# Thirty written-out steps of a fused linear-attention kernel against a hardware loop of fifteen passes over two steps

## The chip, the core and the metric

The kernel runs on one core of a Trainium2 chip. The core has five engines that run their own instruction streams and meet only at semaphores: TensorE (PE; its weight loads are shown as PEld), VectorE (DVE), ScalarE (ACT), GpSimd (POOL) and SyncE (SP), which here only starts DMAs. The metric is the device time of one execution, in microseconds (us).

## The reference, cut to what matters

```python
x = L0_attn_x                                   # (16, 1024, 512) float32
x = x + _L0_attn_ref(_layernorm(x), Wq, bq, Wk, bk, Wv, bv, Wo, bo)
x = x + _L0_ffn_ref(_layernorm(x), gate_w, w1, b1, w2, b2)

def _linear_attn(...):                          # 16 heads of 32, phi = elu + 1
    qp, kp, v = phi(proj(Wq, bq)), phi(proj(Wk, bk)), proj(Wv, bv)
    def step(carry, inp):                       # over the 1024 positions
        kv = kv + einsum('bhd,bhe->bhde', kt, vt)
        ksum = ksum + kt
        return (kv, ksum), einsum('bhd,bhde->bhe', qt, kv) / (einsum('bhd,bhd->bh', qt, ksum)[..., None] + EPS)
    ...
    return out @ Wo.T + bo
```

The second line is a mixture of eight experts with a capacity: an expert that gets more tokens than the capacity is dropped for all of them. With these inputs no expert's count stays within the capacity, so the expert part adds nothing, and the kernel finds this out at run time and skips it.

## The kernel before, in words

The 16,384 tokens are cut into 32 blocks of 512, each of four tiles of 128. A sequence is two blocks long, so every second block starts from an empty attention state. `attention` is a software pipeline over the blocks: in one step the engines do the attention and the output projection of block t ("attn"), the projections Q, K and V of block t+1 ("proj"), and the layernorm and the transposes of block t+2 ("turn"). An object `Step(i, off, parts, base)` says which block a step is for. The function `run` calls an engine's `body` once for each step: first two steps that fill the pipeline, then the full steps (L426 and L427, 30 of them, t = 0 to 29), then two steps that empty it. Each of the five engines calls `run` with its own `body`, so five instruction streams are made from the same list of steps.

All order between the engines is by semaphores that only count up. PE writes its results into a ring of six PSUM banks; `free[bank]` is raised by the engine that has read a bank, `full[bank]` by PE. What value a step waits for is worked out by `Step.lin`, `Step.before` and `Step.use`. Where `i` is a Python integer they give a number that stands in the instruction; where `i` is a loop variable in a register they give an expression of that register, which the engine computes with register instructions of its own.

PE's order within a full step is, for each tile c of four: transposes of the keys (L612), projections (L537, 12 matmuls of 512 columns for each of Q and K, and L551, 24 matmuls of 260 columns for V), the state part (L623) and the tile part (L635) of the attention, the update of the state (L648), the scores of the next tile (L601), more projections, and the output projection (L551, 24 matmuls). A step ends with the output projection of tile 3 and the next begins with the key transposes of tile 0. The helper that makes the scores waits for several banks at once (L595). At the end of a step DVE adds the residual of tile 3 and takes its moments (L894 to L901), ACT has nothing left after the last transpose (L732), POOL computes the gate's logits (L1106 to L1114) and SP stores tile 3 and starts the loads of the next block (L488, L472).

After `attention` comes `experts`. Each engine loads the flag `any_kept` into a register (L1201) and branches over the expert loops if it is zero (L1202).

Of the kernel before, what the change touches and what calls it, by code (L numbers as in the profile page):

```python
# [89 lines left out]
def per_bank(parts):  # L90
    return [sum(BANK[u] == k for u in uses_of(parts)) for k in range(NBANK)]


ALL = ("attn", "proj", "turn")
# [59 lines left out]
def attention(nc, ctx, io, n_blocks, keepers, capacity):  # L154
# [259 lines left out]
    loops = (n_blocks - 2) // 2  # L414
# [3 lines left out]
    def base_at(t):  # L418
        return [a + b * t for a, b in zip(base_0, per_bank(ALL))]

    def run(eng, body, after_first=lambda: None):

        body(Step(0, -2, ("turn",), [0] * NBANK))
        after_first()
        body(Step(0, -1, ("proj", "turn"), base_m1))
        for t in range(n_blocks - 2):  # L426
            body(Step(0, t, ALL, base_at(t)))  # L427
        t = n_blocks - 2
        body(Step(0, t, ("attn", "proj"), base_at(t)))
        body(Step(0, t + 1, ("attn",), [a + b for a, b in zip(base_at(t), per_bank(("attn", "proj")))]))  # L430
# [33 lines left out]
    def _(sp):  # L464
# [44 lines left out]

        give(sp, *stored)  # L510
        run(sp, body, lambda: load_weights(sp))
        for s in stored:
            sp.wait_ge(s.handle, s.at(n_blocks * TPB // 2 * 16))
# [3 lines left out]
    def _(pe):  # L517
# [184 lines left out]

        pe.wait_ge(ident_set.handle, 1)
        run(pe, body)

        pe.wait_ge(chosen.handle, chosen.at(2 * CHOOSE_STEPS))
# [5 lines left out]
    def _(act):  # L712
# [82 lines left out]
        load_biases(act)  # L795
        split_high(act, "wq_t")
        run(act, body, split_first)
        exponential(act, 1)

# [555 lines left out]
```

## Time and profile before

| what | us |
|---|---|
| median of 3 runs (lowest, highest) | 2132.8 (2130.09, 2135.34) |
| the profiled execution, its own time | 2130.09 |
| its span, first to last instruction | 2128.4 |
| PE busy | 2071.7 (97%) |
| PE weight loads busy | 1866.6 (88%) |
| DVE busy | 1504.4 (71%) |
| ACT busy | 703.5 (33%) |
| POOL busy | 494.3 (23%) |

The mean granted TensorE clock is 0.988 of full speed. Busy shares are averages over the span; PE's busy time is counted from pipelined matmuls whose ends are modelled. Register, semaphore and branch instructions are not counted as busy on any engine, though their own rows can be asked for by line. In the rows an engine with a q behind it (PEldq, DVEq) is that engine's sequencer, the part that reads the instructions and hands them on.

### The profile page before, as it was taken

The numbers are of one execution on the slowest core, as the hardware profiler recorded it, in microseconds if no ns is written. First come the engines' busy times: TensorE is split into PE (matmuls) and PEld (weight loads), VectorE is DVE, ScalarE is ACT, GpSimd is POOL, SyncE is SP. The second block draws the span as 40 slices with busy tenths as digits, with TensorE's granted clock in tenths as the row PEclk, the third lists the DMA queues.
The fourth block names the chain that finished last, engine by engine and source line by source line (L and its number), as shares of the span: only waits on it lengthen the run. The fifth ranks groups of instructions, "written<-read, shape, count | busy, mean of one in ns | idle before, by whom it ended". The sixth has DMA issues, their size and how long they took to land.

```text
span 2128.4 us, 61502 instructions
## 1 busy us (share of the span) xinstructions
PE 2071.7 (97%) x26420; PEld 1866.6 (88%) x26420; DVE 1504.4 (71%) x3193; ACT 703.5 (33%) x1415; POOL 494.3 (23%) x739
## 2 busy tenths in 40 slices
PE   6899999999999999999999999999999999999985
PEld 5799888999889999889999889899889999889884
DVE  4677767677766777767677767677767677667667
ACT  3333333333333333333333333333333333333321
POOL 3122222222222221222121222122222122222221
PEclk8999999999999999999999999999999999999997
DMA  4111111111111110111110111111111111111100
GB/s 154 36 51 40 53 51 60 53 51 37 55 51 56 56 51 33 60 51 56 56 51 31 61 51 51 61 51 31 61 51 51 61 51 32 57 55 51 41 32 31
DMA packets 60607, 110.43 MB, mean 52 GB/s; under 512 B 8368, under 2 KB 8368, under 8 KB 60336
## 3 DMA queue, kind: packets, MB, share of 16 engines
q1 hardware_dynamic: 57936, 105.93, 15.0%
q8 instruction: 211, 3.46, 0.7%
q10 hardware_dynamic: 2400, 0.55, 0.1%
q14 instruction: 60, 0.49, 0.1%
HBM read 72.90 MB, written 33.55 MB: 50 GB/s over the span
## 4 chain that ended last, share of the span: by engine, by line
PE 96%; DVE 2%; POOL 1%; issue 0%; DMA 0%; ACT 0%; SPq 0%; POOLq 0%; DVEq 0%
PE ring L551 35%; PE ring L537 33%; PE ring L601 7%; PE num_ps L635 5%; PE num_ps L623 5%; PE ring L612 3%; PE ring L525 3%; PE ring L574 2%; PE kv_ps L648 2%; PE ring L587 1%; POOL s_mask L381 0%; DVE s_mask L805 0%; DMA x_in<-in_x 0%; PE num_ps L331 0%; DVE stats L898 0%
## 5 line engine op out<-in xcount | busy, mean ns | idle before, releaser
L725 ACT ACTIVATE e_tmp<-ring,bias_n 128x512 f32<-128x512 f32 x256 | 175.9, 687 | 522.1 <-PE ring L537 522.1
L1075 POOL TENSOR_TENSOR k_sum<-k_sum,q_raw 128x512 f32<-128x512 f32 x128 | 167.3, 1307 | 727.5 <-DVE k_carry L828 727.5
L805 DVE TENSOR_TENSOR s_mask<-ring,causal 128x512 f32<-128x512 f32 x512 | 316.9, 681 | 0.5
L551 PE MATMUL ring<-wv_hi,xt_hi 128*128 128x260 f32 x1024 | 298.8, 292 | 1.9 <-DVE q_raw L816 1.9
L551 PE MATMUL ring<-wo_hi,o_hi 128*128 128x260 f32 x1024 | 295.5, 289 | 3.1 <-DVE o_lo L1011 3.1
L551 PE MATMUL ring<-wo_hi,o_lo 128*128 128x260 f32 x1024 | 291.5, 285 | 0.0
L551 PE MATMUL ring<-wv_hi,xt_lo 128*128 128x260 f32 x1024 | 290.2, 283 | 0.0
L551 PE MATMUL ring<-wo_lo,o_hi 128*128 128x260 f32 x1024 | 290.1, 283 | 0.0
L551 PE MATMUL ring<-wv_lo,xt_hi 128*128 128x260 f32 x1024 | 289.4, 283 | 0.0
L816 DVE SCALAR_TENSOR_TENSOR k_t<-ring,bias,e_tmp 128x512 f32<-128x512 f32 x128 | 96.1, 751 | 233.1 <-ACT e_tmp L727 231.0
L816 DVE SCALAR_TENSOR_TENSOR q_raw<-ring,bias,e_tmp 128x512 f32<-128x512 f32 x128 | 96.1, 751 | 177.4 <-ACT e_tmp L727 177.4
L537 PE MATMUL ring<-xt_hi,wq_hi 128*128 128x512 f32 x512 | 210.1, 410 | 8.6 <-DVE wq_lo L290 5.9
L551 PEld LDWEIGHTS ring<-wo_hi,o_hi 128*128 128x128 f32 x1024 | 194.6, 190 | 18.6 <-issue 12.8
L537 PE MATMUL ring<-xt_hi,wk_hi 128*128 128x512 f32 x512 | 207.3, 405 | 0.0
L551 PEld LDWEIGHTS ring<-wv_hi,xt_hi 128*128 128x128 f32 x1024 | 193.8, 189 | 9.9 <-issue 2.2
L537 PE MATMUL ring<-xt_hi,wq_lo 128*128 128x512 f32 x512 | 201.3, 393 | 0.0
L537 PE MATMUL ring<-xt_hi,wk_lo 128*128 128x512 f32 x512 | 201.1, 393 | 0.0
L537 PE MATMUL ring<-xt_lo,wq_hi 128*128 128x512 f32 x512 | 200.3, 391 | 0.0
L537 PE MATMUL ring<-xt_lo,wk_hi 128*128 128x512 f32 x512 | 200.0, 391 | 0.0
L551 PEld LDWEIGHTS ring<-wo_lo,o_hi 128*128 128x128 f32 x1024 | 194.3, 190 | 2.9
L551 PEld LDWEIGHTS ring<-wo_hi,o_lo 128*128 128x128 f32 x1024 | 194.1, 190 | 0.0
L551 PEld LDWEIGHTS ring<-wv_hi,xt_lo 128*128 128x128 f32 x1024 | 193.7, 189 | 0.0
(134 smaller groups left out, 4025.5 us busy)
## 6 DMA issues: line engine op xcount, KB each, us to landing
x_in<-in_x SPq DMA_DIRECT2D x128, 256.0 KB, 3.7
res<-in_x SPq DMA_DIRECT2D x128, 256.0 KB, 2.7
out<-res SPq DMA_DIRECT2D x128, 256.0 KB, 2.0
q_raw<-in_wq_t SPq DMA_DIRECT2D x1, 1024.0 KB, 9.2
k_t<-in_wk_t SPq DMA_DIRECT2D x1, 1024.0 KB, 11.3
v_tok<-in_wv_t SPq DMA_DIRECT2D x1, 1024.0 KB, 13.5
k_t<-in_wo_t SPq DMA_DIRECT2D x1, 1024.0 KB, 15.4
q_div<-in_wo SPq DMA_DIRECT2D x1, 1024.0 KB, 14.9
```

Of the source, the lines that this page charges most:

```text
L525: mm = pe.transpose(bank[:, k * P:(k + 1) * P], x_in[:, c, k * P:(k + 1) * P], ident)
L537: mm = pe.matmul(bank, w[a][:, k, g * P:(g + 1) * P], xt[b][:, k, :], start=n == 0, stop=n == 3 * KD - 1)
L551: mm = pe.matmul(bank[:, 0:HW], rows[a](k), w[b][:, k, h, :], start=n == 0, stop=n == 3 * KD - 1)
L574: mm = pe.matmul(bank[g * HD:(g + 1) * HD, 0:BT // 2], head_cols[:, s], k_sum[:, g, s * BT // 2:(s + 1) * BT // 2], start=s == 0, stop=s == 1,
L601: mm = pe.matmul(ring[:, BANK[u], g * P:(g + 1) * P], k_t[rows, par, g, t], q_div[rows, par, g, t], start=True, stop=True, skip_group_chec ...
L612: mm = pe.transpose(bank[:, g * P:(g + 1) * P], k_t[:, st.off % 2, g, c * P:(c + 1) * P], ident)
L623: pe.matmul(num_ps[j * HD:(j + 1) * HD, g], kv_diag[:, g, j * HD:(j + 1) * HD], q_div[:, st.off % 2, g, c * P:(c + 1) * P], start=g == 0, ...
L635: mm = pe.matmul(num_ps[j * HD:(j + 1) * HD, g], v_tok[:, c, col:col + HD], s_mask[:, j, g], start=first_tile(st, c) and g == 0, stop=g == ...
L725: act.activation(e_tmp[:, m], bank, ACT.Relu, bias=bias_n[:, m, g:g + 1], scale=-1.0).then_inc(phi_relu.handle, 1)
L805: dve.tensor_tensor(s_mask[:, j], ring[:, BANK[u]].rearrange("p (g t) -> p g t", g=KD), repeat(causal, KD), ALU.mult).then_inc(free[BANK[u ...
L816: dve.scalar_tensor_tensor(out, bank, bias[:, m, g:g + 1], e_tmp[:, m], ALU.add, ALU.max).then_inc(free[BANK[u]].handle, 1)
L1075: pool.tensor_tensor(k_sum[:, g], k_sum[:, g], q_raw[:, g], ALU.mult).then_inc(prod.handle, 1)
```

## The change

The 30 full steps, which the program writes out one after the other, become a loop of 15 passes whose body holds two steps (`i` is now a register, `loops` is 15). Two steps are needed in the body because even and odd steps use different halves of the double buffers and because only every second block starts from an empty state. The steps before and behind the loop stay as they were. The change is in `run`, so all five engines get a loop each; the loops have no barrier between the engines.

```diff
@@ -423,8 +423,9 @@
         body(Step(0, -2, ("turn",), [0] * NBANK))
         after_first()
         body(Step(0, -1, ("proj", "turn"), base_m1))
-        for t in range(n_blocks - 2):
-            body(Step(0, t, ALL, base_at(t)))
+        with eng.Fori(0, loops) as i:
+            body(Step(i, 0, ALL, base_at(0)))
+            body(Step(i, 1, ALL, base_at(1)))
         t = n_blocks - 2
         body(Step(0, t, ("attn", "proj"), base_at(t)))
         body(Step(0, t + 1, ("attn",), [a + b for a, b in zip(base_at(t), per_bank(("attn", "proj")))]))
```

PE's stream at the seam between step 1 and step 2, before the change. The names are tiles: `wo` the output weights, `o` the attention's result, `k_t` the keys, `wq` the query weights, `xt` the transposed input, each in a high and a low part.

```order
L551 MATMUL ring<-wo_hi,o_hi 128x260
L551 MATMUL ring<-wo_lo,o_hi 128x260
L551 MATMUL ring<-wo_hi,o_lo 128x260
L612 MATMUL ring<-ident,k_t 128x128 [waits ring_free0]
L612 MATMUL ring<-ident,k_t 128x128 x3
L537 MATMUL ring<-xt_hi,wq_hi 128x512 [waits ring_free3,ring_free2,ring_free1,ring_free0]
```

The end of PE's loop body after the change (line numbers are one higher), from which all but the last pass go back to its head.

```order
L552 MATMUL ring<-wo_hi,o_hi 128x260
L552 MATMUL ring<-wo_lo,o_hi 128x260
L552 MATMUL ring<-wo_hi,o_lo 128x260
L426 REGISTER_ALU
L426 COMPARE_AND_BRANCH
```

The head of PE's loop body after the change.

```order
L426 UNCONDITIONAL_BRANCH
L426 ISA
L613 MATMUL ring<-ident,k_t 128x128 [waits ring_free0]
L613 MATMUL ring<-ident,k_t 128x128 x3
L671 REGISTER_ALU [waits ring_free0]
L538 MATMUL ring<-xt_hi,wq_hi 128x512 [waits ring_free3,ring_free1,ring_free2]
```

Between the last output projection and the key transposes there now stand an addition to the counter, the branch, and one fused register instruction (ISA); the matmuls and their order are the same.

PE's stream ahead of the scores of tile 3 in step 0, before the change (`s_mask` the masked scores, `kv_ps` the state).

```order
L635 MATMUL num_ps<-s_mask,v_tok 32x128 x15
L648 MATMUL kv_ps<-v_tok,k_tok 32x32 [waits ring_free2]
L648 MATMUL kv_ps<-v_tok,k_tok 32x32 x15
L601 MATMUL ring<-q_div,k_t 128x128 [waits ring_free1,ring_free2,ring_free0,ring_free5]
L601 MATMUL ring<-q_div,k_t 128x128 x15
```

The same place after the change.

```order
L636 MATMUL num_ps<-s_mask,v_tok 32x128 x15
L649 MATMUL kv_ps<-v_tok,k_tok 32x32 [waits ring_free2]
L649 MATMUL kv_ps<-v_tok,k_tok 32x32 x15
L596 REGISTER_ALU
L596 REGISTER_ALU [waits ring_free0,ring_free5]
L602 MATMUL ring<-q_div,k_t 128x128 [waits ring_free2,ring_free1]
```

Two register additions now stand between the state update and the scores. Over the two steps of the body there are 8 of them at L596, and 55 single and 5 fused register instructions in PE's body in all.

## Rows read from the trace of the kernel before

**Rows 1.** The page: span, busy time by engine, instruction fetch queue of PE, chain.

```profile
span 2128.4 us, 61502 instructions
PE 2071.7 (97%) x26420; PEld 1866.6 (88%) x26420; DVE 1504.4 (71%) x3193; ACT 703.5 (33%) x1415; POOL 494.3 (23%) x739
q8 instruction: 211, 3.46, 0.7%
PE 96%; DVE 2%; POOL 1%; issue 0%; DMA 0%; ACT 0%; SPq 0%; POOLq 0%; DVEq 0%
```

**Rows 2.** Busy time by window (us, busy and instructions by engine, PEclk, DMA share, GB/s).

```profile
0.00:79.35 79.35, 56.06 (x327) 49.25 (x328) 47.11 (x87) 23.58 (x30) 22.89 (x43) 0.87 0.30 103
90.00:2050.00 1960.00, 1959.99 (x25183) 1765.56 (x25182) 1399.25 (x2992) 664.38 (x1347) 456.25 (x667) 1.00 0.15 50
593.20:721.25 128.05, 128.05 (x1650) 115.39 (x1649) 91.53 (x196) 43.39 (x88) 29.80 (x44) 1.00 0.16 51
```

**Rows 3.** Chain of waits around the seam before step 8 (start us, us, what).

```profile
590.66 2.87 PE ring L551 x24
593.53 0.44 PE ring L612 x4
593.97 3.20 PE ring L537 x14
```

**Rows 4.** The branch over the experts, by engine (duration ns min/median/max, start us).

```profile
L1202 ACTq COMPARE_BRANCH  x1: 50/50/50, 2124.6 to 2124.6; - x1
L1202 PEldq COMPARE_BRANCH  x1: 3390/3390/3390, 2124.6 to 2124.6; - x1
L1202 DVEq COMPARE_BRANCH  x1: 76/76/76, 2124.7 to 2124.7; - x1
```

**Rows 5.** DMA from 2120 to 2132 us in 40 slices of 0.3 us.

```profile
GB/s 0 0 0 0 0 0 0 0 0 0 0 0 0 0 0 0 0 0 55 27 0 0 0 0 0 0 0 0 0 0 0 55 0 0 0 0 0 0 0 0
```

**Rows 6.** PE's sequencer waiting at L620, 545 to 551 us.

```profile
L620 PEldq EVENT_SEMAPHORE  x1: 51/51/51, 546.0 to 546.0; - x1
```

**Rows 7.** Weight loads of PE between that and the next.

```profile
545.95:550.10 4.15, 3.17 (x17) 1.00 0.33 108
```

**Rows 8.** PE's weight loads, 550.2 to 552.7 us (start us, us, instruction).

```profile
550.91 0.89 PEld L635 LDWEIGHTS num_ps<-s_mask,v_tok 128*32 128x32 f32 x32
551.78 0.47 PEld L648 LDWEIGHTS kv_ps<-v_tok,k_tok 128*32 128x32 f32 x32
552.30 0.57 PEld L601 LDWEIGHTS ring<-q_div,k_t 32*128 32x128 f32 x16
```

**Rows 9.** PE's sequencer waiting at L595, 545 to 556 us.

```profile
L595 PEldq EVENT_SEMAPHORE  x2: 51/51/51, 552.1 to 552.2; - x2
```

**Rows 10.** Register instructions: a move on SP, a fused one on PE.

```profile
L1348 SPq MOVE  x4: 29/34/42, 0.0 to 0.2; - x4
...
L1201 PEldq FUSED_REGOPS  x1: 165/165/165, 2124.3 to 2124.3; - x1
```

**Rows 11.** DVE around that seam (in brackets: idle before, and what ended it).

```profile
594.10 0.69 DVE L898 BATCH_NORM_STATS2 stats<-res 128x6 f32<-128x512 f32 x1
594.93 0.18 DVE L901 BATCH_NORM_AGGREGATE mv<-stats 128x2 f32<-128x6 f32 x1
598.20 0.75 DVE L816 SCALAR_TENSOR_TENSOR q_raw<-ring,bias,e_tmp 128x512 f32<-128x512 f32 x1 [3.09 <-ACT e_tmp L727]
```

**Rows 12.** Windows, columns as in rows 2: three idle stretches of PE, two with what followed.

```profile
56.20:58.20 2.00, 0.14 (x2) 0.12 (x2) 1.93 (x7) 1.32 (x2) 1.63 (x1) 1.00 0.00 0
58.40:61.90 3.50, 3.50 (x19) 3.50 (x18) 2.10 (x5) 0.00 (x0) 1.28 (x1) 0.51 0.00 0
2084.00:2086.40 2.40, 0.00 (x0) 0.00 (x0) 2.37 (x5) 0.21 (x1) 0.00 (x0) 0.91 0.03 7
2086.00:2089.30 3.30, 2.81 (x13) 2.81 (x14) 3.27 (x5) 0.60 (x1) 0.90 (x1) 0.50 0.25 79
63.80:66.50 2.70, 0.00 (x0) 0.00 (x0) 2.21 (x3) 0.80 (x2) 0.00 (x0) 1.00 0.00 0
```

## The prediction

> **What bounds the kernel now.** First the page: PE is busy for 97% of the span and is 96% of the chain that ended last [rows 1]. A busy PE alone proves little, since its matmuls' ends are modelled, so next the windows: from 90 to 2050 us PE is busy for 1959.99 of 1960.00 us at full clock, and DVE, the next engine, for 1399 [rows 2]. Two steps take 128.05 us, and PE has no gap in them [rows 2]. The chain around a seam between steps runs on PE alone, from the output projection (24 matmuls in 2.87 us, 0.12 us each) through four transposes (0.11 us each) to the query projection (14 in 3.20 us, 0.23 us each) [rows 3]. So in the 30 steps that the change touches, the time is the length of PE's stream. What other engines spend costs nothing up to their slack, and whatever stops PE's stream is paid in full. There is nothing to win there either: no wait stands in PE's way that a loop could remove.
>
> **What the change adds.** The matmuls, their order, the DMAs and the semaphores stay. Three things come: 14 jumps back on each engine, register instructions, and waits against registers in place of constants.
>
> **The jump back on PE.** The written-out program is read from memory as it runs: 211 packets of 3.46 MB on q8 [rows 1], 16.4 KB each. PE's loads and matmuls are 52,840 instructions [rows 1], with some 1,100 waits 64 bytes each, so a packet is a block of 256 instructions. The loop body has 1,650 matmuls and as many loads [rows 2] and 100 other instructions, 3,400 or 13 blocks. What a jump costs when its target is not at hand is in the trace once, at the branch over the experts: 50 ns on ACT (and on SP), 76 on DVE, 3390 on PE [rows 4]. On PE it skips some 320 instructions, on the others under a block. In those 3.39 us one block is fetched: the packet starts 1.0 us after the branch and lasts 1 us, and the branch ends 1.3 us after that; the fetch of the following block starts 3.7 us after the first, thus only once PE is in the block that it jumped to [rows 5]. A body of 13 blocks read in this way is not at hand when it is begun again. I therefore take 3.39 us for each jump back.
>
> A part of this is hidden, because the sequencer hands instructions on ahead of PE. At L620 it waits at 545.95 us (its first row says 546.0) and 17 more loads follow before the instruction behind that wait starts [rows 6, 7]: it is 16 or 17 pairs of load and matmul ahead. At the end of the body these are output projections of 0.12 us: 1.95 us of cover. From handing on the last one, then: 0.1 us for the addition, 3.39 for the branch, 0.2 for the fused instruction (0.165 on PE) [rows 10], in all 3.7 us against 1.95 of cover, a hole of 1.75 us.
>
> The Trainium skill, Advanced Engine Details and Errata, section Engine Queue Depths, gives TensorE a queue of 64 on trn2. Were that 32 pairs here, the cover would be 3.84 us and this first hole nothing. The row shows 17 pairs, so the sum goes by the row.
>
> **The second fetch.** Where the loop head stands in its block matters. Ahead of the first full step are 327 matmuls, 328 loads [rows 2] and some 28 waits and other instructions, 683, which is 85 short of three blocks, and the launch puts instructions of its own before them: from the times of the first fetches I estimate 50 to 75. So 10 to 35 instructions of the head's block remain. The fetch of the next block begins when PE enters that block and takes the same 3.4 to 3.7 us, of which the sequencer, at about 14 ns an instruction (L635, 32 pairs in 0.89 us, rows 8), uses under 0.5. It stops again, with a fused instruction, four transposes and on average three query matmuls handed on, which keep PE for 0.44 + 0.7 = 1.1 us. Second hole: 3.6 + 0.1 less the 0.4 that the start itself took and the 1.1, about 2.2 us; by the room it is between 1.0 and 3.0. Together 1.75 + 2.2 = 3.9 us per jump, 14 jumps: 54.6 us. The bounds are 0 (the block is kept, or fetched in the cover) and 5.8 us (the branch is only taken once PE has run dry, so that the cover of 1.95 is lost as well). The first and last pass cost nothing: what they go to stands right behind.
>
> **The clock.** PE's granted clock fell to 1.2 GHz behind idle stretches of 1.9 and 2.4 us, for 3.4 us each, and not behind one of 2.8 us [rows 12]. A hole of 1.75 and one of 2.2 us close together may do that too. At half clock 3.4 us of work take twice as long as at full, a loss of 1.7 us, but some of the low stretch would lie in the second hole. I take 0.8 us a jump, 11 us, with bounds of 0 and 1.7, 24 us in all.
>
> **Register instructions on PE.** Most stand where the sequencer is far ahead and cost nothing. Ahead of the scores it is not: the 32 loads of L648 take 0.47 us, 15 ns each [rows 8], which the sequencer just keeps up with. The two waits there are at 552.1 and 552.2 us and the scores start at 552.30 [rows 8, 9], so nothing covers another instruction. The loop puts 8 additions there per pass, 120 in all. PE's addition is not in the trace. A move on SP takes 34 ns, a fused operation on PE 165 [rows 10], and PE's own waits follow each other at 0.1 us [rows 9]. The last is nearest: 12 us, between 4 and 20.
>
> **The other engines.** DVE's body (290 instructions), ACT's (156) and SP's are longer than a block of theirs or nearly so, and may pause for 3.4 us as well, once per 128 us. DVE reaches its branch at 594.9 us and has nothing to do until 598.2, an idle of 3.09 us that ACT's result ends [rows 11], and with PE 3.9 us later the slack is 7. ACT's branch comes before the 2.9 us of output projection; SP's load of x is wanted a tile later. I cost them at nothing. If DVE's pause were 7 us instead, its slack over two steps, 128.05 less 91.53 us busy [rows 2], would take up the delay before PE missed a bank. POOL is busy for 29.8 us in two steps.
>
> **The sum.** On the profiled execution, 2130.1 us, whose span is 2128.4: 54.6 + 11.2 + 12.0 = 77.8, giving 2207.9. That execution is 2.7 us under the median of the runs, so 2210 us is the forecast, 3.6% slower. Not in the sum, but in the range: the long branch over the experts need not be long in a program laid out differently, at most 3.3 us back.
>
> **Rivals.**
> - *One fetch only (chance 0.22).* If the next block is asked for together with the first, or the head stands early in its block, only the hole of 1.75 us remains, and the clock falls less often (0.4 us): 14 x 2.15 = 30 us, with 12 for registers 2130.1 + 42 + 2.7 = 2175 us. For it: holes of 1.2 to 1.5 us are too short to judge the clock by. Against it: the 3.7 us between the two fetches [rows 5].
> - *The branch waits for an empty PE (0.10).* 14 x (5.8 + 1.7) = 105 us, 2130.1 + 105 + 12 + 2.7 = 2250 us. For it: nothing in the trace, since PE was idle at its only branch; ordinary waits do not behave so [rows 6, 7].
> - *The jump is cheap (0.12), the other side: not slower.* Place: the same branch. If PE's 3.39 us were the wait for a block that had just been asked for by ordinary reading on, and a jump back is served within the 1.95 us of cover, PE never starves. Price: 14 times nothing, and with additions of 34 ns 4 us less 3.3 at the end: 2133 to 2137 us. It decides if the fetch behind the branch takes under 1.95 us in all. For it: 50 to 76 ns on three engines. Against it: they jump over less than a block.
> - The Trainium skill, Advanced Engine Details and Errata, section Control Flow Timing, puts a compare-and-branch at about 108 ns. By that alone 14 of them are 1.5 us, the rival above; PE's row shows 3390 ns, so here the figure holds for a target at hand at most.
>
> **How the numbers follow.** The forecast's own case has 0.50, with 2190 to 2228 by the room in the block (14 x 1.0 either way) and the clock; 0.06 is left for what I have not seen. The range runs from 2150, under the single fetch with cheap additions, to 2248, just short of the drained PE, and leaves out the cheap jump and most of the case at 2250. A measurement of this kernel tells a change of about 0.3%, 6.4 us, from none. The cheap jump is within that in most of its chance; faster would need a gain at the seams that no row shows. Faster 0.04, same 0.09, slower 0.87.
>
> **What would show it.** In the profile of the changed kernel: a branch row on PE with 14 long entries of 3.4 us and a short one; PE's windows no longer full, with about 4 us missing per 128 us in two holes, one ahead of the key transposes of tile 0 and one within the first query projection; "issue" or the sequencer named as what ended them; q8 with about as many packets as before plus one or two per pass; PEclk below 1.00 in some of these stretches; the scores' loads starting 0.1 us later for each addition. The prediction is wrong if the branch entries are short, if there is one hole, or if PE's waits name DVE or ACT at the head of the body.

## The result

The changed kernel takes 2183.0 us (median of 4 runs, 2181.7 to 2183.9) against 2131.5 us (4 runs, 2129.25 to 2135.34) for the kernel before. The ratio is 1.024, with an interval of 1.0222 to 1.0257: 2.4% slower. The forecast was 2210, in a range of 2150 to 2248; the direction and the two holes were as forecast, the second at 13 of the 14 jumps, but the time is 27 us less. The profiled execution took 2182.4 us, its span is 2180.4, 52.0 us more than before.

The page of the kernel after, to be read beside [rows 1]: span, busy time by engine, the instruction fetch queues of PE (q8) and of DVE (q14), and the chain.

```profile
span 2180.4 us, 65139 instructions
...
PE 2083.9 (96%) x26420; PEld 1869.8 (86%) x26420; DVE 1506.4 (69%) x3193; ACT 704.3 (32%) x1415; POOL 495.5 (23%) x739
...
q8 instruction: 251, 4.11, 0.8%
...
q14 instruction: 12, 0.10, 0.0%
...
PE 94%; issue 2%; DVE 2%; POOL 1%; DMA 0%; ACT 0%; SPq 0%; POOLq 0%; DVEq 0%
```

PE does the same 26,420 matmuls; 2% of the chain is now "issue", time in which PE waited for nothing but its own sequencer. PE's program is fetched in 251 packets in place of 211. The windows of two passes and of the loop, columns as in [rows 2], say how much a pass misses: 131.70 us in place of 128.05, with PE idle for 3 of them and no other engine busier. The last line is the one stretch of the loop that shows a low clock.

```profile
205.00:336.70 131.70, 128.80 (x1652) 115.55 (x1651) 91.80 (x198) 43.44 (x88) 29.90 (x44) 1.00 0.16 50
336.70:468.40 131.70, 128.62 (x1650) 115.35 (x1649) 91.56 (x197) 43.43 (x88) 29.90 (x44) 1.00 0.15 50
90.00:2100.00 2010.00, 1967.38 (x25167) 1764.21 (x25166) 1399.57 (x2988) 664.69 (x1347) 457.39 (x667) 1.00 0.15 49
1529.00:1533.00 4.00, 3.57 (x12) 2.92 (x13) 0.18 (x1) 0.60 (x1) 2.81 (x9) 0.63 0.67 230
```

Where: the chain around the fourth jump (start us, us, what) against the seam before, which was one piece of PE work after the other [rows 3].

```profile
602.46 2.87 PE ring L552 x24
605.33 1.79 issue
607.12 0.65 PE ring L613 x4
607.77 1.62 PE ring L538 x7
609.39 0.71 issue
610.10 2.01 PE ring L538 x8
```

The loop's own instructions by engine (duration in ns min/median/max). PE's branch lasts 3.6 us in 14 of its 15 executions and 83 ns in the last, where it falls through; no other engine's is over 72 ns.

```profile
L426 PEldq ALU_OP  x15: 32/32/32, 207.6 to 2052.4; - x15
L426 PEldq COMPARE_BRANCH  x15: 83/3621/3880, 207.7 to 2052.5; - x15
...
L426 DVEq COMPARE_BRANCH  x15: 50/56/72, 211.4 to 2056.2; - x15
```

What PE's loads waited for between 90 and 2100 us (total us, times, longest).

```profile
PEld num_ps L624 <- issue: 32.1, 107, 0.4
PEld ring L613 <- issue: 25.2, 14, 2.1
PEld ring L538 <- issue: 16.3, 13, 1.7
PEld ring L552 <- issue: 12.8, 31, 0.4
PEld ring L602 <- issue: 10.3, 48, 0.2
```

The same view of the kernel before.

```profile
PEld num_ps L623 <- issue: 32.7, 108, 0.6
...
PEld ring L551 <- issue: 12.8, 31, 0.4
...
PEld ring L601 <- issue: 3.0, 15, 0.2
```

The lines for L624 and L552 answer to L623 and L551 of before and are no part of the change. New are L613 (the key transposes behind the jump), L538 (inside the first query projection) and most of L602 (the scores). Taken from the start of one load to the start of the next at these places, after less before, the 52 us are: first hole 26.0 (14 times 1.85), second hole 16.1 (13 times 1.24), scores 9.7, and 1.6 in one stretch of half clock, which stands where the fourteenth second hole would be. The two steps behind the loop take 2.4 longer, at a mean granted clock of 0.73 in place of 0.78, and what follows the last load takes 2.4 less, with a branch over the experts that is 3.0 us shorter. These come to 53.4; 1.4 us come back in small pieces, half of them in the transposes right behind the first hole.

How the second hole comes about is seen in PE's weight loads behind that jump (in brackets the idle time before).

```profile
607.11 0.42 PEld L613 LDWEIGHTS ring<-ident,k_t 128*128 128x128 f32 x4 [2.00 <-issue]
607.50 0.19 PEld L538 LDWEIGHTS ring<-xt_hi,wq_hi 128*128 128x128 f32 x1
...
608.99 0.19 PEld L538 LDWEIGHTS ring<-xt_lo,wq_hi 128*128 128x128 f32 x1
610.10 0.19 PEld L538 LDWEIGHTS ring<-xt_hi,wq_lo 128*128 128x128 f32 x1 [0.92 <-issue]
```

Four transposes and eight projection pairs are handed on, then nothing for 0.9 us. With the fused instruction, the addition and two waits these are 28 instructions: so many stood behind the loop's head in its block, and the following block was still on its way.

The branch over the experts is no longer long on PE: 381 ns in place of 3390 [rows 4].

```profile
L1203 PEldq COMPARE_BRANCH  x1: 381/381/381, 2179.0 to 2179.0; - x1
```

### The profile page after: what moved, and what is told of

Read it like the earlier page. It is cut to its first block, busy times and chain, and to the rows that moved or that the text cites. A ratio compares the mean times of both kernels' runs of the same rounds, so it can differ in the third digit from the quotient of the medians.

```text
span 2180.4 us, 65139 instructions
## 1 busy us (share of the span) xinstructions
PE 2083.9 (96%) x26420; PEld 1869.8 (86%) x26420; DVE 1506.4 (69%) x3193; ACT 704.3 (32%) x1415; POOL 495.5 (23%) x739
## 4 chain that ended last, share of the span: by engine, by line
PE 94%; issue 2%; DVE 2%; POOL 1%; DMA 0%; ACT 0%; SPq 0%; POOLq 0%; DVEq 0%
PE ring L552 35%; PE ring L538 33%; PE ring L602 7%; PE num_ps L636 5%; PE num_ps L624 5%; PE ring L613 3%; PE ring L526 2%; PE ring L575 2%; PE kv_ps L649 1%; PE ring L588 1%; DMA x_in<-in_x 0%; POOL s_mask L381 0%; DVE s_mask L806 0%; PE num_ps L331 0%; DVE stats L899 0%
## 5 line engine op out<-in xcount | busy, mean ns | idle before, releaser
L552 PE MATMUL ring<-wv_hi,xt_hi 128*128 128x260 f32 x1024 | 298.9, 292 | 1.9 <-DVE q_raw L817 1.9
L552 PE MATMUL ring<-wo_hi,o_hi 128*128 128x260 f32 x1024 | 296.7, 290 | 2.8 <-DVE o_lo L1012 2.8
L552 PE MATMUL ring<-wo_hi,o_lo 128*128 128x260 f32 x1024 | 292.6, 286 | 0.0
L552 PE MATMUL ring<-wo_lo,o_hi 128*128 128x260 f32 x1024 | 291.4, 285 | 0.0
L552 PE MATMUL ring<-wv_hi,xt_lo 128*128 128x260 f32 x1024 | 290.2, 283 | 0.0
L552 PE MATMUL ring<-wv_lo,xt_hi 128*128 128x260 f32 x1024 | 289.4, 283 | 0.0
L538 PE MATMUL ring<-xt_hi,wq_hi 128*128 128x512 f32 x512 | 210.7, 412 | 8.7 <-DVE wq_lo L290 6.7
L538 PE MATMUL ring<-xt_lo,wq_hi 128*128 128x512 f32 x512 | 201.0, 393 | 13.6 <-issue 13.6
L552 PEld LDWEIGHTS ring<-wo_hi,o_hi 128*128 128x128 f32 x1024 | 195.8, 191 | 18.2 <-issue 12.8
L538 PE MATMUL ring<-xt_hi,wk_hi 128*128 128x512 f32 x512 | 207.1, 405 | 0.0
L552 PEld LDWEIGHTS ring<-wv_hi,xt_hi 128*128 128x128 f32 x1024 | 193.6, 189 | 9.8 <-issue 2.2
L538 PE MATMUL ring<-xt_hi,wq_lo 128*128 128x512 f32 x512 | 201.7, 394 | 0.0
L538 PE MATMUL ring<-xt_hi,wk_lo 128*128 128x512 f32 x512 | 200.9, 392 | 0.0
L538 PE MATMUL ring<-xt_lo,wk_hi 128*128 128x512 f32 x512 | 200.5, 392 | 0.0
L552 PEld LDWEIGHTS ring<-wo_lo,o_hi 128*128 128x128 f32 x1024 | 195.5, 191 | 2.9
L552 PEld LDWEIGHTS ring<-wo_hi,o_lo 128*128 128x128 f32 x1024 | 195.4, 191 | 0.0
L552 PEld LDWEIGHTS ring<-wv_hi,xt_lo 128*128 128x128 f32 x1024 | 193.7, 189 | 0.0
```

Source lines behind the costliest of these rows:

```text
L538: mm = pe.matmul(bank, w[a][:, k, g * P:(g + 1) * P], xt[b][:, k, :], start=n == 0, stop=n == 3 * KD - 1)
L552: mm = pe.matmul(bank[:, 0:HW], rows[a](k), w[b][:, k, h, :], start=n == 0, stop=n == 3 * KD - 1)
```

## The experiments

The theory was that of the prediction: all of the loss is in PE's stream, in a fetch of the jump's target, a fetch of the next block, and in the additions ahead of the scores. The main rival was that another engine's loop delays PE. Where no other is named, a ratio is to the kernel before on the same chip, and the edits are to the changed kernel.

**Which engine's loop costs.** Two kernels give the loop to PE alone, or to all but PE.

```diff
-        with eng.Fori(0, loops) as i:
+        if eng.engine == nc.tensor.engine:      # pe_flat; pe_loop has != here
+            for t in range(n_blocks - 2):
+                body(Step(0, t, ALL, base_at(t)))
+        else:
+          with eng.Fori(0, loops) as i:
```

PE written out, loops on the other four:

> The loop on DVE, ACT, POOL and SP, PE's 30 steps written out as before. Theory (all of the 52 us is in PE's own instruction stream: two fetch holes and register additions): the time of the kernel before, 2131 us, within 5. Rival (the loops of the other engines, whose jumps and register waits delay results that PE waits for, carry a part): 2140 us or more, and PE's waits name DVE or ACT.

PE looped, the other four written out:

> The loop on PE alone, the four other engines written out. Theory: as slow as with the loop on all five, 2183 us within 3. Rival (the others' loops carry a part): clearly under 2183 us. It also tells what the others' instruction fetches cost: in the changed kernel they have stopped, here they are back.

Measured: 2132.7 us without PE's loop, 1.000 (0.9989 to 1.0011); 2183.1 us with PE's loop alone, 1.0247 (1.023 to 1.0264), the time of the whole change. PE's loop carries the loss by itself. DVE's fetches stop while it loops (q14 has 12 or 13 packets with its loop and 59 to 61 where it runs the steps written out): its body of 290 instructions stays at hand.

**Is it the loop's frame?** One pass over thirty steps.

```diff
-        with eng.Fori(0, loops) as i:
-            body(Step(i, 0, ALL, base_at(0)))
-            body(Step(i, 1, ALL, base_at(1)))
+        with eng.Fori(0, 1) as i:
+            for t in range(n_blocks - 2):
+                body(Step(i, t, ALL, base_at(t)))
```

> All 30 steps in the body of a loop of one pass: every wait goes by a register and has its register instructions, but nothing jumps back. Theory (8 additions per two steps ahead of the scores, 93 ns each): 10 to 11 us over the kernel before, 2141 to 2142 us. Rival (register instructions are hidden and the trace's later starts of the scores come from the holes): 2131 us. Other rival (they cost more elsewhere than the scores show): 2150 us or more.

Measured: 2131.8 us, 0.9999 (0.9987 to 1.0011). It does not test what it was built for: a loop of one pass has a counter whose value is known, the builder wrote constants into the waits, and the trace shows a single addition on each engine (61,517 instructions in place of 61,502, three more per engine). It says only that a loop frame without a jump costs nothing.

**The second hole.** 48 additions to an unused semaphore, ahead of PE's first wait, move the head of the loop by 48 instructions.

```diff
+        for _ in range(48):
+            pe.sem_inc(pad.handle, 1)
         pe.wait_ge(ident_set.handle, 1)
         run(pe, body)
```

> The changed kernel with 48 additions to an unused semaphore ahead of PE's first wait, where PE is idle for 11 us. They move the loop's head 48 instructions on, from 14 short of the end of a 256-instruction block to some 34 behind its start. Theory (the second hole is the fetch of the block behind the head's): it goes, 16.6 us less, 2166 us, and the hole ahead of the key transposes stays at 1.65 us a jump. Rival (the second hole is something of the first query projection or of the semaphores there): it stays, 2183 us.

Measured: 2163.6 us, 1.0151 (1.0133 to 1.0169). Of PE's idle times between 90 and 2100 us the first hole is left and the second gone.

```profile
PE ring L614 <- issue: 21.1, 14, 1.9
PE ring L603 <- issue: 1.2, 7, 0.2
```

With 236 instructions behind the head in its block, the next block arrives before PE needs it. 48 instructions that do nothing make the kernel 19.4 us faster than the changed one, 3 us more than the second hole alone; 1.6 of these are the stretch of half clock, which the loop of this profile does not have. So the second hole is a matter of where the head stands.

**The additions.** The values for the waits of the scores are worked out ahead of L623 (before; L624 after), where the sequencer is well ahead of PE, and kept in registers.

```diff
+        def early(st, c):
+            return {u: pe.snap(pe.to_reg(st.claimed(u))) for u in scores_of(c)}
...
+                    at = early(st, (c + 1) % TPB)
                     from_state(st, c)
```

> The changed kernel with the registers that the scores wait against computed ahead of L623, where PE's sequencer is 16 pairs ahead, in place of right before the scores. Theory (8 additions of 93 ns per pass are exposed there): 9.7 us less than the changed kernel, 2173 us, and the scores start 0.15 us after the last load of the state update everywhere, as before. Rival (the later starts come from the register waits themselves and not from the additions ahead of them): 2183 us.

Measured: 2172.0 us, 1.0196 (1.018 to 1.0212), 11 us under the changed kernel. PE's loads wait as before the change at the scores, and the holes stay:

```profile
PEld ring L618 <- issue: 25.0, 14, 2.1
PEld ring L538 <- issue: 18.6, 14, 1.6
...
PEld ring L607 <- issue: 3.0, 15, 0.2
```

An addition's own row is 32 ns, but at the scores of the changed kernel it costs 93: with one addition the scores start 0.61 us after the state update, with none 0.52 [rows 8], with two 0.70. In the changed kernel at 563 us:

```profile
563.31 0.47 PEld L649 LDWEIGHTS kv_ps<-v_tok,k_tok 128*32 128x32 f32 x32
563.92 1.01 PEld L602 LDWEIGHTS ring<-q_div,k_t 32*128 32x128 f32 x32
```

**Fewer jumps.** Three passes over ten steps.

```diff
-        with eng.Fori(0, loops) as i:
-            body(Step(i, 0, ALL, base_at(0)))
-            body(Step(i, 1, ALL, base_at(1)))
+        with eng.Fori(0, 3) as i:
+            for t in range(10):
+                body(Step(i * 5, t, ALL, base_at(t)))
```

> A loop of three passes with ten steps each: 2 jumps in place of 14, all waits and their register instructions as in the changed kernel. Theory (3.05 us a jump and 9.7 us for the additions ahead of the scores): 2131.8 + 6.1 + 9.7 = 2148 us, up to 3 less if the branch over the experts is short. Rival (register instructions cost nothing beyond the jumps): 2138 us. Rival (something else of the loop costs in proportion to the steps): over 2155 us.

Measured: 2145.0 us, 1.0065 (1.0049 to 1.008), 13.4 us over before. By the starts of the loads the two jumps cost 6.1 us, 3.1 each, and the scores 10.5: the holes follow the number of jumps and the additions do not. It also shows something about the other engines, whose bodies are now five times as long. The loop's rows around the first jump (duration ns, start us):

```profile
L426 PEldq COMPARE_BRANCH  x1: 3640/3640/3640, 721.7 to 721.7; - x1
...
L426 DVEq COMPARE_BRANCH  x1: 63/63/63, 725.4 to 725.4; - x1
L426 PEldq FUSED_REGOPS  x1: 59/59/59, 725.4 to 725.4; - x1
...
L426 DVEq FUSED_REGOPS  x1: 74/74/74, 728.3 to 728.3; - x1
...
L426 POOLq COMPARE_BRANCH  x1: 45/45/45, 728.7 to 728.7; - x1
L426 POOLq FUSED_REGOPS  x1: 59/59/59, 732.3 to 732.3; - x1
```

DVE's branch row is 63 ns, but its next instruction starts 2.9 us later, POOL's 3.6 us later. On these engines the stall stands behind the branch row, on PE inside it. It cost nothing here: the one wait of PE that names DVE (6.5 us, once) is in the kernel before too.

**Covering the jump.** PE's loop alone is cut elsewhere: not at the end of a step but in the middle of tile 0's key projection, with `first` once ahead of the loop. The last 16 pairs ahead of the jump are then of 0.23 us each, 3.7 us, not of 0.12.

```diff
+        def first(st):
+            turn_keys(st, 0)
...
+            chunk(st, 0, 0)
+            project(st, "K", 0, range(0, 2))
...
+        first(Step(0, 0, ALL, base_at(0)))
+        with pe.Fori(0, loops) as i:
+            body(Step(i, 0, ALL, base_at(0)), True)
+            first(Step(i, 1, ALL, base_at(1)))
+            body(Step(i, 1, ALL, base_at(1)), True)
+            first(Step(i, 2, ALL, base_at(2)))
```

> The changed kernel with PE's loop cut at another place: the passes begin and end after tile 0's key transposes, its query projection and half of its first key projection. The matmuls and their order are the same. Theory (a jump takes 3.3 to 3.9 us, and what is not covered by the 16 pairs handed on ahead is a hole): the 16 pairs are now projections of 0.23 us, 3.65 us of cover, so at most 0.3 us of hole is left per jump, and the head has some 220 instructions of its block left, so no second hole. Left are the register additions, 10 us: 2141 us, with PE's branch rows still 3.3 to 3.9 us long. Rival (the branch itself stops PE, or drains it): 2165 us or more.

Measured: 2139.3 us, 1.0041 (1.0025 to 1.0056). The branch rows are as long as ever:

```profile
L719 PEldq COMPARE_BRANCH  x15: 83/3483/3916, 210.4 to 2012.7; - x15
```

and yet PE's idle times between 90 and 2100 us have neither hole:

```profile
PE ring L615 <- DVE s_mask L827: 9.1, 2, 6.5
PE ring L604 <- issue: 0.9, 5, 0.2
PE num_ps L626 <- issue: 0.4, 1, 0.4
```

The first of these lines is there before the change too. A jump that takes 3.5 us is free where the sequencer has 3.7 us of work handed on. What is left is the additions: by the starts of the loads the scores cost 9.9 us, and 2.4 come back behind the last load.

**Nothing but layout.** 96 of the unused additions in the kernel before.

> The kernel before with 96 additions to an unused semaphore ahead of PE's first wait, in PE's idle start. Theory (the 3.39 us of PE's branch over the experts are the wait for a block of instructions that was asked for only just before): the block is asked for earlier, the branch takes under 0.5 us, and the kernel 3 us less than before, 2128.8 us. Rival (the branch is long whenever its target is in another block): no change. Other rival (the 96 instructions delay the start): up to 5 us more.

Measured: 2129.4 us over 11 runs, 0.999 (0.9981 to 0.9999), 2.2 us less than before. The branch over the experts:

```profile
L1205 PEldq COMPARE_BRANCH  x1: 387/387/387, 2128.0 to 2128.0; - x1
```

The 3.39 us of [rows 4] were no price of the branch as such, but of where its target stood. Nor is 3.39 a fixed size: with PE's 30 steps written out as before, the same branch took 3890 ns in the kernel that loops the other four engines and 3856 in the one with a single pass. This is the one version here whose interval lies below the kernel before, barely.

**Both mends together**, the cut in the key projection and the early values.

> Both mended: PE's loop cut within the first key projection, and the registers of the scores' waits computed ahead of L623. Theory (the two fetch holes and the exposed additions are the whole cost of the loop): the two gains add up. The moved cut measured 2139.3 us with 9.9 us of it in the scores' later starts, so 2129.4 us, which is some 2 us under the kernel before, since the branch over the experts is short in this layout (0.48 against 3.39 us). Rival (moved additions take from the sequencer's lead and open a hole at a jump or ahead of L623): 2135 us or more.

Measured: 2131.8 us over 11 runs, 1.0004 (0.9995 to 1.0013): as fast as before, some 2 us short of what was expected. In its profile the scores wait as before the change, but PE's branch rows are longer than in the same place two experiments earlier, and the cover no longer reaches (the profile is of the slowest of the 11 executions, 4.0 us over their median):

```profile
L725 PEldq COMPARE_BRANCH  x15: 83/3972/4307, 212.3 to 2009.5; - x15
```

The loads it delays in the key projection:

```profile
PEld ring L539 <- issue: 5.8, 13, 0.8
```

The jump falls into the loads of the next block's x, so the next experiment moved it away from them. But these loads lay over the jump in the kernel with the cut alone too: in the 2.5 us of a fetch there the DMA engines moved 149 and 157 GB/s (from 211.2 and 597.2 us), here 123 and 138 (from 213.1 and 1624.5 us).

**The cut in tile 2**, same mends, with 20 unused additions to place the head (`turn_keys(st, 2)`, `chunk(st, 2, 0)` and half of `project(st, "K", 3)` as the first part).

> The same two mends as in the kernel with both (PE's loop is cut in the middle of a projection, with the second half of it, 16 pairs of 0.23 us, as cover of the jump; the values of the scores' waits are worked out ahead of L623), but the cut is in tile 2, after the third query projection's last chunk and half of the last key projection, in place of tile 0, and 20 additions to an unused semaphore ahead of PE's first wait leave the head at the start of its block. In the kernel with both, the jump fell into the loads of the next block's x, its branch rows were 3.7 to 4.3 us long, and holes of at most 0.4 us in the key projection came to 5.9 us in all. Theory A: those loads lengthen the fetch. Then the branch rows here are 3.4 to 3.7 us, PE has no hole, and with the short branch at the end (3.0 us less) the time is 2128.5 to 2129.5 us by the kernel before's 2131.4, a ratio of 0.999. Theory B: the cover of 3.65 us is a little short for any jump: the branch rows and holes are as before, and the time is 2131 to 2132.5 us, a ratio of 1.000.

Measured: 2168.4 us, 1.0179 (1.0163 to 1.0195), far from either theory. PE's branch rows:

```profile
L730 PEldq COMPARE_BRANCH  x15: 83/3464/3788, 237.2 to 2071.8; - x15
```

What PE waited for:

```profile
PE ring L540 <- issue: 21.2, 14, 2.1
PE ring L610 <- issue: 5.6, 10, 0.8
```

The jump itself is covered, but a second hole of 1.5 us follows each: five or six pairs are handed on behind the jump, then nothing. The head was not at the start of its block but 11 instructions from its end. The place had been worked out with 70 instructions of the launch ahead of the program; the 28 that the changed kernel hands on behind its jump give 56, and 56 also gives the 11 seen here. So the miss is one of arithmetic, and a third measurement of the second hole: by PE's own waits a room of 28 costs 1.0 us (in the changed kernel; 1.1 with the early values, 1.2 with PE's loop alone), of 11 it costs 1.5, of 236 nothing. Behind 4 of the 14 holes the granted clock was low for a while, behind the first as here (columns as in [rows 2]; PE does nothing for 1.95 us of the first window):

```profile
241.00:244.50 3.50, 1.55 (x8) 0.89 (x6) 0.75 (x1) 0.38 (x1) 0.00 (x0) 1.00 0.32 80
244.50:250.00 5.50, 5.50 (x130) 4.91 (x131) 1.55 (x3) 2.68 (x7) 0.00 (x0) 0.69 0.01 3
```

That is 1.7 us each where it happens; behind the other ten the scores are late, since the sequencer has not got ahead again (L610 above). PE's waits and the low clock (21.2 + 5.6 + 6.8, less 3.0 at the end) make 30.6 of the 37.2 us between the two spans. The starts of the loads account for all of it: the 14 jumps cost 2.2 to 4.0 us each, 41.7 together (26.7 in the projection, 10.7 at the scores, 4.3 in the parts between), and 1.5 come back at the start of the program and 2.4 at its end, which leaves 0.6 over. The additions were moved here, and with early values alone the scores waited as before the change; so the 10.7 at the scores are a price of the jump, paid after the hole.

Why a fetch takes longer at one jump than at the next stays open. The rows of 3.46 us here would fit the loads of x as the reason, but a store lay over the fetch here (111 GB/s from 238.0 to 240.5 us), and the kernel with the cut alone, under the same loads, had 3.48 us where the one with both mends had 3.97, on another chip. Nor do the loads explain the spread within a run: in the changed kernel the fetched block is all that moves in the 2.5 us behind 604.0 and 735.7 us, and yet the one branch took 3821 ns and the other 3340.

**How much stays at hand.** Two kernels have a smaller body on PE, by leaving out computation.

> The changed kernel, of which the split products of the projections and of the output projection are left out but for high by high, so PE's loop body has about 2,640 instructions, 10.3 blocks of 256, in place of 3,408. Its time is no one's claim; the question is the branch row of PE. If what stays at hand on PE is 8 blocks (2,048 instructions), as some of the rows of the other engines suggest with a half of that (DVE's body of 290 instructions, 2.3 of its blocks of 128, stays, 464 on POOL, 3.6 blocks and up to 5 touched, does not), the 14 rows are long, 3.3 to 3.9 us, and the instruction fetch goes on at 10 to 12 packets a pass. If 16 blocks or more stay, 14 rows are 0.05 to 0.1 us long and the fetch stops after the first pass. The body of 3,408 instructions (13.3 blocks) leaves both open.

> As the kernel with 2,640 instructions, with more left out: of each projection only the first quarter of the sum, the state's part of the attention, and three of four groups of the scores, so PE's body has about 1,710 instructions, 6.7 blocks. Its time is no one's claim. If 8 blocks stay at hand on PE, its 14 long branch rows become 0.05 to 0.1 us and the instruction fetch of PE stops after the first pass (some 25 packets in all in place of 100 or more). If only two blocks stay at hand and DVE's case has another reason, the rows stay at 3.3 us and more, and the fetch goes on at 7 packets a pass.

The loop rows of PE and its fetch queue with about 2,640 instructions:

```profile
L426 PEldq COMPARE_BRANCH  x15: 83/3404/3844, 172.1 to 1576.6; - x15
```

and with fewer still (with its values the experts do run, so it takes 9694 us, and still fetches less):

```profile
L426 PEldq COMPARE_BRANCH  x15: 76/208/239, 164.9 to 1547.3; - x15
```

The 1,710 instructions of the expectation were a miscount. A pass shows 704 loads and as many matmuls (columns as in [rows 2]), which with 114 others are 1,522 instructions, 5.9 blocks:

```profile
264.00:363.00 99.00, 66.58 (x705) 46.56 (x704) 91.22 (x197) 41.89 (x88) 29.51 (x44) 0.62 0.19 64
```

Its q8 has 13 packets in the whole program, the other's 191. So 5.9 blocks stay at hand on PE and 10.3 do not, and a jump back to what is at hand takes 0.21 us. Where between the two the limit lies, no run shows. The Trainium skill, Advanced Engine Details and Errata, section ISA Cache, gives TensorE 128 KB and lines of 16 KB with 256 instructions, from which I estimate 2,048 instructions or 8 blocks, and both runs agree with that. The same section's "Only 2 cache lines!" does not hold for this chip's PE, since a body of 5.9 blocks did not miss.

## Why the prediction was right, and where it missed

- **The bound, and who pays.** Right: the time is the length of PE's stream, and PE's loop alone costs all of it.
- **The branch.** 14 long entries and a short one, as said: 3.62 us in the median for 3.39 from one row of the experts' branch [rows 4]. That a body of 13 blocks isn't at hand was argued from how it is read [rows 5]; the kernel with 1,522 instructions shows that the argument holds only because of the body's size. A smaller one would have made it wrong.
- **First hole.** 1.75 us forecast, 1.85 measured by the starts of the loads, 1.5 us more over 14 jumps. The cover of 16 or 17 pairs from [rows 6, 7] is right, as the cut in the key projection showed from the other side. The Trainium skill's queue of 64 for TensorE (Advanced Engine Details and Errata, section Engine Queue Depths) would have hidden this hole were it 32 pairs; the rows, with 17 pairs, decide against that.
- **Second hole.** The mechanism was right and a term mis-sized. Of the room of 10 to 35 instructions a middle value was taken, with three projection pairs of cover; the room was 28, with eight pairs. By the same sum, 3.6 + 0.1 - 0.4 less 0.44 + 8 x 0.23 = 2.28 gives 1.0; measured are 1.2, in 13 holes, against the 2.2 taken in 14. That is 14 us too much, half of the error.
- **The clock.** This step failed. 11 us were taken, from holes that together are as long as those of [rows 12]; PE's granted clock stayed at 1.00 through 13 of the 14 jumps, with one stretch of some 3.4 us at half clock, 1.6 us. The two holes are shorter together (3.1 us) than the 3.9 us assumed, and 2 us of work lie between them. In the kernel cut in tile 2 a low clock followed 4 of 14 holes of about 2 us, so the risk was real and its size was not. 9.6 us too much. The stretch given as 2.8 us without a fall behind it is 2.70 in [rows 12], and what followed it is in none of the rows there. It is this window (columns as in [rows 2]):

```profile
66.50:70.00 3.50, 3.44 (x29) 3.48 (x30) 2.67 (x7) 0.60 (x1) 0.00 (x0) 1.00 0.02 5
```

- **Registers.** 12 us forecast; 9.7 by the starts of the loads, 11 by the experiment that takes them away. The 0.1 us between PE's own waits was the right neighbour, not the 34 ns of a move.
- **The other engines.** Free, as said, but not for the reason given: they didn't pause at all, because their short bodies stay at hand (DVE's next instruction starts 0.24 to 0.28 us behind its branch). Where they do pause (ten steps a pass), the slack covers it.
- **The end.** The 3.0 us given back by the branch had been left out of the sum and put in the range; the 2.4 us that the two steps behind the loop take longer were no term at all. The two nearly cancel.
- **The fetch queue.** One or two packets more per pass were forecast; there are 40 more over 14 jumps, nearly three each. A pass ends with the block asked for ahead and starts again in a part-used one; with the head early in its block, behind 48 additions, there are 27 more, two each.

Together: 14.0 + 9.6 + 2.3, less 1.5 for the first hole, and the 1.4 in small pieces are the 25.8 us between the 77.8 forecast and the 52.0 between the spans. The rest of the 27 is mostly that the forecast put the median 2.7 us over its profiled execution, and the measured one lies 0.6 over its own. Of the rivals, the single fetch is what the kernel becomes with 48 unused additions (2163.6 us; 2175 had been worked out), and the cheap jump is what the kernel with 5.9 blocks has.

## What to carry to other kernels

A hardware loop on the engine that bounds the kernel costs one fetch of its target per pass unless the body stays at hand, and a second if its head stands near the end of its block; count the body's instructions before writing the loop (on PE 1,522 stayed at hand and 2,640 did not). If it is too long, put the jump where the instructions already handed on last longer than the fetch (long matmuls, not short ones), and see from the trace how many are handed on behind the jump. Work out register values for waits where the sequencer is ahead, not ahead of a run of short matmuls.

## What the hardware showed that was not expected

- PE keeps a body of 5.9 blocks of 256 instructions at hand and not one of 10.3; a jump back is 0.21 us in the one, and in those that are not kept 3.3 to 4.3. The other engines kept a body of 290 instructions (DVE) and not one of 464 (POOL, in the kernel with ten steps).
- A taken branch to code that is not at hand shows its stall in the branch's own row on PE, but behind a row of 45 to 63 ns on DVE and POOL. A short branch row proves nothing there.
- The branch over the experts took 3390 ns on PE in the kernel before, and 387 with nothing changed but 96 instructions ahead of it.
- A register addition whose row is 32 ns delays PE's short matmuls by 93.
- A one-step body on PE would be 1,704 instructions, 6.7 blocks, between the two sizes measured, so whether it stays at hand is not shown. Even and odd steps would have to share it, which the double buffers and the two-block sequences don't allow as written; it was not tried.
